# Graph network kernel: scattering edge messages with one product a tile on doubled messages

**Profile.** The page is one execution under the profiler, slowest core; times in us unless marked ns, Lnnn a source line. Parts: engine busy times, 40 slices in busy tenths (PEclk is TensorE's granted clock), DMA queues, the critical chain, the costliest instruction groups (busy, mean ns, idle before and its releaser), DMA issues. The chain is left out here.

```text
span 5560.3 us, 125887 instructions
## 1 busy us (share of the span) xinstructions
PE 4115.3 (74%) x31967; PEld 3093.9 (56%) x31967; DVE 3269.5 (59%) x7378; ACT 2966.0 (53%) x7228; POOL 3262.0 (59%) x3335
## 2 busy tenths in 40 slices
PE   1079996599961999975997779999399894155574
PEld 1068885478751666653773256666277552155552
DVE  3945557588876333337879943333688799622266
ACT  0268885556655555544872235455288324755547
POOL 0876662377732655524878965554188687677710
PEclk6589998799985999987999989999699997577785
DMA  9466774755547555541334455545133334622224
GB/s 255 85 165 180 179 179 100 157 152 155 156 119 205 123 121 120 120 99 52 119 108 95 95 133 120 120 120 123 32 122 120 90 92 96 141 79 79 79 65 145
DMA packets 1204167, 680.39 MB, mean 122 GB/s; under 512 B 625921, under 2 KB 1100477, under 8 KB 1202266
## 3 DMA queue, kind: packets, MB, share of 16 engines
q1 hardware_dynamic: 1039724, 532.72, 36.6%
q0 software_dynamic: 63360, 65.01, 6.3%
q10 hardware_dynamic: 100948, 81.22, 4.7%
HBM read 379.93 MB, written 298.10 MB: 122 GB/s over the span
## 5 line engine op out<-in xcount | busy, mean ns | idle before, releaser
L1989 DVE COPY zT_l<-zTp_l 128x512 f32<-128x512 f32 x196 | 135.6, 692 | 898.4 <-PE alp_l L1907 645.8
L933 ACT ACTIVATE hot_e<-iota_n,rel 128x256 f32<-128x256 f32 x980 | 422.8, 499 | 417.5 <-PE part_e L956 405.6
L973 DVE TENSOR_TENSOR acc<-acc,part_e 128x128 f32 x1176 | 336.1, 286 | 468.4 <-PE part_e L956 343.0
L1964 ACT ACTIVATE leak_l<-tp_l,bcat 128x512 f32<-128x512 f32 x588 | 375.6, 685 | 433.2 <-PE tp_l L1919 407.5
L956 PE MATMUL part_e<-z_e,hot_e 128*128 128x128 f32 x1568 | 284.7, 356 | 381.9 <-DVE acc L1687 187.0
L1059 POOL DMA_INDIRECT z_l<-h_d,src_i x392 | 384.6, 981 | 289.3 <-PE zTp_l L1100 193.2
L1059 POOL DMA_INDIRECT z_l<-g_d,src_i x392 | 383.9, 979 | 287.5 <-PE zTp_l L1100 191.4
L1969 ACT ACTIVATE leak_l<-tp_l,bcat 128x256 f32<-128x256 f32 x784 | 307.0, 475 | 346.4 <-PE tp_l L1926 346.4
L956 PEld LDWEIGHTS part_e<-z_e,hot_e 128*128 128x128 f32 x1568 | 262.1, 261 | 404.4 <-DVE acc L1687 187.3
L1059 POOL DMA_INDIRECT z_e<-h_d,src_i x392 | 377.5, 963 | 185.8 <-issue 96.2
L1195 POOL DMA_INDIRECT z_e<-h_d,row_of_e x392 | 383.1, 977 | 124.3 <-issue 114.0
(11 more groups left out here) (419 smaller groups left out, 11081.9 us busy)
## 6 DMA issues: line engine op xcount, KB each, us to landing
m_d<-m_e ACTq DMA_DIRECT2D x196, 256.0 KB
m_d<-m_m SPq DMA_DIRECT2D x196, 256.0 KB
h_d<-h SPq DMA_DIRECT2D x56, 448.0 KB
relb_e<-rel_d SPq DMA_DIRECT2D x196, 128.0 KB
near_e<-h_d SPq DMA_DIRECT2D x392, 64.0 KB
near_e<-g_d SPq DMA_DIRECT2D x392, 64.0 KB
relb_l<-rel_d SPq DMA_DIRECT2D x196, 128.0 KB, 3.3
near_l<-h_d SPq DMA_DIRECT2D x392, 64.0 KB
```

Of the source, the lines that this page charges most:

```text
L933: ins = self.nc.scalar.activation(self.hots[k][:, t, :], self.S["iota_n"][:, :], ACT.Abs, scale=-1.0, bias=self.S["rel"][:, ds(n * BLK + t ...
L973: ins = self.nc.vector.tensor_tensor(x, x, part[:, t % 2, :, 0:x.shape[2]], ALU.add)
L1964: nc.scalar.activation(leak[u % 2][:, q, :], tp[q][:, :], ACT.Relu, bias=bcat[:, 0, q:q + 1], scale=1.0 - SLOPE).then_inc(leak_ready, 1)
```

**Starting point.**

| what | before |
|---|---|
| median of 3 runs | 5558.16 us |
| the profiled execution: time, span | 5562.45 us, 5560.3 us |
| PE, PEld busy | 4115.3 us (74%), 3093.9 us (56%) |
| DVE, ACT, POOL busy | 3269.5 us (59%), 2966.0 us (53%), 3262.0 us (59%) |
| DMA moved | 680.39 MB |
| scatter products (L956) | e0 and e1: 3,136; m0 and m1: 3,136; e3: 1,568 records |
| adds to `acc` (L973) | e0, e1, e3: 1,176; m0, m1: 784 |

**Task.**

```python
h = relu(layernorm(x))                                      # L0: gated edges
z = concat([h[dst], h[src], edge_attr]); m = sigmoid(z @ W_f + b_f) * softplus(z @ W_s + b_s) * gate
x = x + segment_sum(m, dst) + h
h = relu(layernorm(x))                                      # L1: plain edges
m = relu(concat([h[src], h[dst], e]) @ W1 + b1) @ W2 + b2
x = x + segment_sum(m, dst)
h = relu(layernorm(x))                                      # L2: two attention layers of 5 heads
e = leaky_relu(xl[src] + xr[dst]); a = softmax over dst of (e . att)
out = segment_sum(a * xl[src], dst).mean(heads) + bias      # self loops included
h = relu(layernorm(x))                                      # L3: copied edges
agg = segment_sum((h * deg_out**-0.5)[src], dst) * deg_in**-0.5   # then @ W + b, batch norm, elu
```

**Modification.**

`hot` becomes 128x128 a tile: `rel`, an edge's place in its window of 256, is reduced to its place in its node tile, and `part_of` holds two flags an edge, which of the two node tiles it belongs to. A new step `pick` writes each message twice side by side (`split`), once times each flag, on VectorE; in m0 and m1 the last two of four tiles are done by ScalarE (`pick_too`). One product a tile then gives both windows. Messages are stored without padding to 128 columns. The in-degree, before an extra column of ones in e1, is now one in m0. In e0, e1 and e3 the products of a block fill one PSUM bank, with two banks in turn. In e0 the projection runs one block behind the turn, and gates, message and scatter one block later than before. In e1 the bias goes in by a product, and ScalarE makes the message that VectorE made.

```diff
+AW = C + H + 1
     def hot(self, act, n, u):
+        hot = self.hots[u % self.deep]
+        need(act, self.summed, BLK * (n - self.deep + 1))
         for t in range(self.on_act):
-            ins = self.nc.scalar.activation(self.hots[k][:, t, :], self.S["iota_n"][:, :], ACT.Abs, scale=-1.0,
+            ins = self.nc.scalar.activation(hot[:, t, :], self.S["iota_n"][:, 0:P], ACT.Abs, scale=-1.0,
                                             bias=self.S["rel"][:, ds(n * BLK + t, 1)])
...
+    def pick(self, dve, n, u, m):
+        tiles = slice(0, self.picked_first)
         need(dve, self.summed, BLK * (n - 1))
+        self.nc.vector.tensor_tensor(self.split[u % 2][:, tiles, :, :], wide(m[:, tiles, :], 2, WIN),
+                                     wide(self.S["part_of"][:, ds(n * BLK, self.picked_first), :], 3, self.width), ALU.mult).then_inc(self.picked, 1)
+    def pick_too(self, act, n, u, m):
+        need(act, self.summed, BLK * (n - 1))
+        for t in range(self.picked_first, BLK):
+            for w in range(WIN):
+                ins = self.nc.scalar.activation(self.split[u % 2][:, t, w, :], m[:, t, :], ACT.Copy, scale=self.S["part_of"][:, ds(n * BLK + t, 1), w])
+        ins.then_inc(self.picked_too, 1)
...
     def multiply(...):
-            for w in range(WIN):
-                mm = self.nc.tensor.matmul(self.parts[t // 2][:, t % 2, w, :], self.hots[k][:, t, w * P:(w + 1) * P], m[:, t, :],
-                                           start=True, stop=True)
+            mm = self.nc.tensor.matmul(part, self.hots[u % self.deep][:, t, :], self.split[u % 2][:, t, :, :],
+                                       start=True, stop=True)
...
# gated_edges, TensorE
                 def body(n, u, i):
                     turn(n, u, i)
-                    if has(n, 2):
-                        scatter(n - 2, u + UN - 2)
-                    project(n, u)
+                    if has(n, 1):
+                        project(n - 1, u + 1)
+                    if has(n, 3):
+                        sums.multiply(pe, n - 3, u + UN - 3)
...
# gated_edges, VectorE
                 def body(n, u, i):
-                    near.hot(dve, n, u, i)
+                    if has(n, 3):
+                        message(n - 3, u + 1)
+                        finish_message(n - 3, u + UN - 3, i + (u - 3) // RINGS)
+                    if has(n, 2):
+                        sums.match(dve, n - 2, u + UN - 2)
+                    if has(n, 3):
+                        pick(n - 3, u + UN - 3)
+                    if not (isinstance(n, int) and n + 1 >= NB):
+                        near.hot(dve, n + 1, u + 1, i)
                     if has(n, 4):
-                        sums.add(dve, n - 4, sums.windows(dve, n - 4))
...
+                        sums.add(dve, n - 4, u)
# attention_messages
-        sums = NodeSums(nc, S, ctx, name, C + H)
+        sums = NodeSums(nc, S, ctx, name, WIDTH, picks_on_act=2)
...
                 def body(n, u, i):
+                    if has(n, 2):
+                        pick(n - 2, u + UN - 2)
                     weigh(n, u)
                     if has(n, 2):
-                        sums.add(dve, n - 2, sums.windows(dve, n - 2))
+                        sums.add(dve, n - 2, u)
```

More of the change, by code:

```diff
@@ L216, in setup @@
 def setup(nc, io, S):
-    acc, acc3, ident, ones, iota_n, iota_b = (S[k] for k in ("acc", "acc3", "ident", "ones", "iota_n", "iota_b"))
+    acc, acc3, ident, iota_n = (S[k] for k in ("acc", "acc3", "ident", "iota_n"))
     dstf, rel, src_i, dst_i, gate = (S[k] for k in ("dstf", "rel", "src_i", "dst_i", "gate"))
@@ L228, in sem @@
             return ctx.sem((name))
+        ones = sb("ones", [P, P])
         rows_i = sb("rows_i", [CT, 2, 4, P], I32)
@@ L511, in _ @@
                 chain(nc.vector.tensor_copy(S["bias3"][0:3, :].rearrange("p (q c) -> p q c", q=2), wide(whole[:, :], 1, 2)))
[L513 to L521, removed]
+                for vec, rows in (("bfc", "bfc3"), ("b1b", "b1b3")):
+                    for i in range(3):
+                        chain(nc.vector.tensor_copy(cut_b[:, 0:C], S[vec][0:3, :]))
+                        chain(nc.vector.tensor_copy(cut[:, i, 0:C], cut_b[:, 0:C]))
+                        chain(nc.vector.tensor_tensor(S[vec][0:3, :], S[vec][0:3, :], cut[:, i, 0:C], ALU.subtract))
+                    chain(nc.vector.tensor_scalar(whole[:, 0:C], cut[:, 0, 0:C], ident[0:3, 0:1], None, ALU.mult))
+                    for i in range(1, 3):
+                        chain(nc.vector.scalar_tensor_tensor(out=whole[:, 0:C], in0=cut[:, i, 0:C], scalar=ident[0:3, i:i + 1], in1=whole[:, 0:C],
+                                                             op0=ALU.mult, op1=ALU.add))
+                    chain(nc.vector.tensor_copy(S[rows][0:3, :].rearrange("p (q c) -> p q c", q=BLK), wide(whole[:, 0:C], 1, BLK)))
                 chain(nc.vector.tensor_reduce(bl_one[:, :], bl_col[:, :], AX.X, ALU.add))
@@ L916, with __init__, hot @@
 class NodeSums:
[L921 to L926, removed]
+    def __init__(self, nc, S, ctx, name, width, on_act=BLK, picks_on_act=0, deep=RINGS):
+        self.nc, self.S, self.width, self.on_act, self.picked_first, self.deep = nc, S, width, on_act, BLK - picks_on_act, deep
+        self.sums_to = S["acc3"] if width == C else S["acc_h"][:, :, 0:width]
+        self.hots = [ctx.enter_context(nc.sbuf_tensor(f"hot_{name}_{k}", [P, BLK, P], F32)) for k in range(deep)]
+        self.split = [ctx.enter_context(nc.sbuf_tensor(f"split_{name}_{k}", [P, BLK, WIN, width], F32)) for k in range(2)]
+        self.whole = width == C
+        self.parts = [ctx.enter_context(nc.psum_tensor(f"part_{name}_{k}", [P, BLK, WIN, C] if self.whole else [P, 2, WIN, MOVED], F32)) for k in range(2)]
+        self.apart, self.hot_ready, self.summed, self.added, self.picked = (
+            ctx.sem(f"{n}_{name}") for n in ("apart", "hot_ready", "summed", "added", "picked"))
         self.matched = ctx.sem(f"matched_{name}") if on_act < BLK else None
-    def hot(self, act, n, k):
-        need(act, self.summed, BLK * (n - 1))
+        self.picked_too = ctx.sem(f"picked_too_{name}") if picks_on_act else None
+    def hot(self, act, n, u):
+        hot = self.hots[u % self.deep]
+        need(act, self.summed, BLK * (n - self.deep + 1))
         for t in range(self.on_act):
-            ins = self.nc.scalar.activation(self.hots[k][:, t, :], self.S["iota_n"][:, :], ACT.Abs, scale=-1.0,
+            ins = self.nc.scalar.activation(hot[:, t, :], self.S["iota_n"][:, 0:P], ACT.Abs, scale=-1.0,
                                             bias=self.S["rel"][:, ds(n * BLK + t, 1)])
@@ L936, in hot @@
         act.wait_ge(self.apart, n + 1)
-        ours = self.hots[k][:, 0:self.on_act, :]
+        ours = hot[:, 0:self.on_act, :]
         self.nc.scalar.activation(ours, ours, ACT.Relu, scale=-1.0, bias=1.0).then_inc(self.hot_ready, 1)
-    def match(self, dve, n, k):
-        need(dve, self.summed, BLK * (n - 1))
-        for t in range(self.on_act, BLK):
-            ins = self.nc.vector.tensor_scalar(self.hots[k][:, t, :], self.S["iota_n"][:, :], self.S["rel"][:, ds(n * BLK + t, 1)], None, ALU.is_equal)
-        ins.then_inc(self.matched, 1)
@@ L949, in multiply @@
+    def pick_too(self, act, n, u, m):
[4 more added lines that the diff above has]
+        ins.then_inc(self.picked_too, 1)
+    def multiply(self, pe, n, u):
         need(pe, self.hot_ready, n + 1)
+        pe.wait_ge(self.picked, n + 1)
         for t in range(BLK):
-            if t % 2 == 0:
-                need(pe, self.added, BLK * (n - 1) + t + 2)
+            if self.whole:
+                part = self.parts[u % 2][:, t, :, :]
+                if t == 0:
+                    need(pe, self.added, BLK * (n - 1))
+            else:
+                part = self.parts[t // 2][:, t % 2, :, 0:self.width]
+                if t % 2 == 0:
+                    need(pe, self.added, BLK * (n - 1) + t + 2)
@@ L959, in multiply @@
+            if t % 2 and not self.whole:
                 mm.then_inc(self.summed, 2)
+        if self.whole:
+            mm.then_inc(self.summed, BLK)
     def windows(self, dve, n):
@@ L964, in windows, with add @@
                                                              skip_runtime_bounds_check_because="setup clamps the node of an edge to N - 1 ahead of taking its tile")[1]
-    def add(self, dve, n, los):
+    def add(self, dve, n, u):
+        los = self.windows(dve, n)
         for t in range(BLK):
-            if t % 2 == 0:
-                dve.wait_ge(self.summed, BLK * n + t + 2)
+            if self.whole:
+                part = self.parts[u % 2][:, t, :, :]
+                if t == 0:
+                    dve.wait_ge(self.summed, BLK * (n + 1))
+            else:
+                part = self.parts[t // 2][:, t % 2, :, 0:self.width]
+                if t % 2 == 0:
+                    dve.wait_ge(self.summed, BLK * n + t + 2)
             need(dve, self.added, BLK * n + t)
```

(159 more changed lines are left out.)

136 lines of the change are left out of this document (66 added, 70 removed).

**Effect.** The kernel now needs 1.4% more time.

The changed kernel takes 5640.2 us (median of 6 runs, 5630.4 to 5645.7) where the kernel before takes 5558.7 us: 1.45% slower, ratio 1.0145 with a 95% interval of 1.0131 to 1.0158. The profiled execution took 5640.29 us, its span is 5638.5 us.

A forecast was written before the change was run, and what follows sets the result against it. It took GpSimd's gathers to bound e1 and, after the change, e0, and a full VectorE to bound m0 and m1. Terms -60 - 3 - 8 + 82 and some 4 us for setup gave +15 us, 5573 us, range 5495 to 5635.

The forecast's parts named there:

- e0 falls to GpSimd's pace, 497 to 505 us, which gives -60 us: Stage e0: half the scatter products leave a nearly full TensorE, so GpSimd's 392 gathers set the pace; gain 60 us.
- e1 gives 3 us: Stage e1: already at GpSimd's gather limit of 497 us, the work removed isn't on the path; gain 3 us.
- e3 gives 8 us, setup takes 4: Stage e3: some 8 us go, mostly waits for slots now freed at the pick; setup's flags and bias add 4 us.
- VectorE is full in m0 and m1, and halving the products gives nothing back: Stages m0 and m1: no gathers, VectorE full with multiplies every 3.13 us; halving TensorE's products gains nothing.
- The pick costs 0.42 us a block, 41 us a stage: VectorE's new operation in m0 and m1: 0.42 us for each of 98 blocks, 41 us a stage, 82 us for both.
- The way to the other side: m0's 3.13 us is partly TensorE's pace, so the pick costs 20 us a stage; 5531 us; chance of faster 0.34.

**Why the prediction was right in direction and wrong in size.**

The prediction had 5573 us as the likeliest case, from -60 us in e0, -3 in e1, -8 in e3, +82 in m0 and m1 together and +4 in setup. The kernel takes 5640 us, just above the range of 5495 to 5635 us.

The main cause of the outcome: in the two attention message stages VectorE was already full, and the change gave it one more multiply a block (the pick: 280 or 276 elements, both operands in SBUF), which had to wait for GpSimd's adds. A block went from 3.26 us (316.5 us over 97 periods) to 3.94 us (382.3 us), 0.68 us more, and the two stages lost 136 us by landmarks in the traces. With their old scatter put back and all else of the change kept, the kernel took 5502.5 us, faster than before. Of the 0.68 us, about half is the pick itself and half its waiting: with the pick moved out of the adds' way a block was 0.32 us longer than before. The pick met an add in three blocks of four; where it met none it took 0.45 us, and over 86 blocks of the first of the two stages its mean was 782 ns.

Step by step:

- **e0 falls to GpSimd's pace, 497 to 505 us, which gives -60 us.** The total came out, -58.2 us, in part by luck. From the first gather to the last the stage took 516 us instead of 563, only 47 us less: the 89 us of waits for TensorE became 4 us, but the gathers themselves took 1013 ns instead of 963, and the time between them that is called issue grew as well. Another 10 us came from behind the last gather, where the last add to `acc` started 22 us after that gather's start instead of 32, and which the prediction didn't count. How much halved products, smaller `hot` matrices and the new order each gave in e0 wasn't separated.
- **e1 gives 3 us.** It missed: +6.6 us. The stage stayed at GpSimd's pace, as said, but its gathers took 1000 ns instead of 977, which for 392 of them is 9 us. What delays the gathers of e0 and e1 stays open. The pick alone doesn't seem to: in e3 it runs beside the gathers too, and they took 947 ns instead of 944.
- **e3 gives 8 us, setup takes 4.** Right in kind for e3, -4.6 us; setup took 0.1 us more, up to the first gather.
- **VectorE is full in m0 and m1, and halving the products gives nothing back.** It held. TensorE's scatter products halved (1,568 records a stage to 784), and in 240 us of m0 it was busy for 151 us where it had been busy for all 240, and the stages got longer.
- **The pick costs 0.42 us a block, 41 us a stage.** This step failed, by its size: 68 us a stage. Of the 63 us by which the traces miss the sum of +15 us, 54 lie here. The term was built from element counts, 0.44 us alone, with a little added for 'a busy GpSimd' from the 1001 ns of another operation on two SBUF operands. The pick's own cost was even below it: with the pick moved straight behind the two multiplies, and products and adds a block later, m0 took 347.8 us against 316.5, 0.32 us a block, and the kernel 5567 us. What was missing is that the contention isn't a slower rate but a wait for the rest of the other engine's instruction. The wait must be read from what GpSimd does at the moment when the pick comes, and the timeline of before could have shown that its three adds (1.27, 0.73 and 0.73 us) fill 2.73 us of a block of 3.26.
- **The way to the other side,** VectorE's pace being TensorE's passed on, so that the pick costs half, 20 us a stage: it wasn't so. Without its waits the pick cost 31 us a stage, between this and the 41 us of the forecast.

The trace of the kernel before also had the wait itself, in the very operation whose 1001 ns, a mean of six, the prediction took for a rate:

```profile
4374.50 0.69 DVE L2485 TENSOR_TENSOR half_sum_a<-prod_a 128x512 f32<-128x512 f32 x1
...
4376.50 0.72 POOL L2459 TENSOR_TENSOR total_a<-half_sum_a,rest_a 128x256 f32<-128x256 f32 x1
4376.69 1.07 DVE L2485 TENSOR_TENSOR half_sum_a<-prod_a 128x512 f32<-128x512 f32 x1
```

These are two of the same additions: one that started while GpSimd was idle took 0.69 us, one that started 0.19 us into an add of GpSimd took 1.07 us.

That the wait is for GpSimd's instruction has three supports. Where the pick met the 0.73 us add it ended 0.30 us behind that add; put between two adds to `acc`, where it met the 1.27 us add, it took 1049 ns and again ended 0.30 us behind it. With two of GpSimd's three adds cut to 4 of 64 channels (most of the sum over heads left out), it took 451 ns in its unchanged place and the kernel took 5570 us. And with order alone changed, all work kept, it took 441 ns and the kernel 5567 us, while GpSimd's add was stretched from 1270 to 1404 ns. VectorE's operations with one operand in PSUM kept their durations through all of this (811 to 820 ns for 640 elements, 295 to 301 ns for 140). A third reading of the pick, that it makes other work late, doesn't fit: VectorE's idle time was 0.64 us a block before and after the change, and it waited for scatter products for only 3.5 us in the whole first stage.

The Trainium skill, page "SBUF — State Buffer", section "SBUF: two separate sides", says that VectorE and GpSimd contend for one pair of ports, that an operation of VectorE with two SBUF inputs takes it against a GpSimd operation that reads SBUF, and that whoever starts first holds it for the whole instruction while the other "fully blocks". By that rule a pick that comes 0.14 us into a 0.72 us add waits 0.58 us; the trace agrees in kind: the pick took 0.88 us there and 0.45 alone, 0.43 us more, so that some 0.15 us of its own start seems to pass during the wait. The addition of 512 elements above gives the same: 0.69 us alone, and an end 0.54 us behind GpSimd's add.

One edit made it worse. With the pick between the two multiplies it was shorter (531 ns) and yet the kernel took 5720 us: the products came so late behind the pick that VectorE waited 1.05 us a block ahead of the adds instead of 0.51, at a granted TensorE clock of 0.82 instead of 1.00. A place is good only if it is clear of the other engine's instruction and also early enough for the engine that uses the result.

**What to carry to other kernels.**

Before adding an operation to VectorE, look at whether both operands lie in SBUF and what GpSimd is doing when it will be issued: against a stream of GpSimd adds its price was its own time plus most of the rest of the running add. Place it where GpSimd is between instructions, and let its consumer run a block later. Halving TensorE's products is worth something only where TensorE ends the waits. Here e0, where it did, gained 58 us by the whole change, and m0 and m1, where it didn't, lost 136, so the same helper should have been applied stage by stage (5502 us instead of 5640).

**What the runs showed of the hardware that was not expected.**

- The blocked engine's record contains its wait as duration: the same 280-element multiply shows as 441, 451, 531, 782 and 1049 ns in mean, by its place and by what GpSimd does. A group's mean alone doesn't tell a slow operation from a blocked one; the timeline does.
- In e3 halving the products made each slower, at no cost. This is the busy time of each engine from 4900 to 5300 us (PE, PEld, DVE, ACT, POOL, then the granted TensorE clock, DMA share and GB/s), before, and then after:

```profile
4900.00:5300.00 400.00, 235.01 (x1285) 216.31 (x1284) 92.12 (x320) 221.40 (x401) 302.34 (x321) 0.76 0.26 79
```

```profile
4900.00:5300.00 400.00, 159.71 (x624) 137.77 (x624) 162.29 (x387) 151.42 (x399) 297.55 (x314) 0.50 0.19 51
```

  The granted clock fell from 0.76 to 0.50, the lower of its two levels (1.2 GHz), and half the products took 160 us instead of 235: a third less work time, not half.
